# Gathers ahead of scatters, a bfloat16 table, sums inside the experts' stage, and eight unread products

## The diff under test

Four things change. The table's operands are bfloat16. After the table TensorE waits for the gate and up weights and makes eight products of 128 x 512 whose results nobody reads. In the experts' stage a gather is placed ahead of the scatter of the tile four before it, and waits only for the turn that frees its buffer (there are still two). The last stage is dissolved into the experts' stage: SyncE waits for the scatters there, and VectorE adds after its last tile.

```diff
+IDLE_PRODUCTS = 8
...
-        rows = m.sb("row_of_pick", [P, PICKS, P])
-        value = m.sb("value_of_pick", [P, PICKS, 2, TILES])
+        rows = m.sb("row_of_pick", [P, PICKS, P], BF16)
+        value = m.sb("value_of_pick", [P, PICKS, 2, TILES], BF16)
...
             mm.then_inc(table_done, 1)
+            pe.wait_ge(w_in, 16 * 2 * EXPERTS)
+            for _ in range(IDLE_PRODUCTS):
+                pe.matmul(ps[:, 7, :], allones[:], wg[:, 0, 0, 0:512], start=True, stop=True)
...
+        @block.sync
+        def _(sp):
+            for s in range(2):
+                sp.wait_ge(y_out[s], 16 * (TILES // 2))
+            for t in range(NT):
+                sp.dma_start(picks[:, t], y_rows.rearrange("(k n q) e -> n q k e", k=TOPK, q=P)[t]).then_inc(pick_in[t], 16)
+            for t in range(NT):
+                sp.wait_ge(added[1], t + 1)
+                sp.dma_start(out[t * P:(t + 1) * P], r[:, t]).then_inc(stored, 16)
+            sp.wait_ge(stored, 16 * NT)
+
         @block.gpsimd
         def _(pool):
+            def ahead(t):
+                if t < TILES:
+                    pool.wait_ge(xt_done, t - 1)
+                    gather(pool, x, x_rows, of_slot, t, x_in)
+
+            ahead(2)
+            ahead(3)
             for t in range(TILES):
-                if t + 2 < TILES:
-                    pool.wait_ge(xt_done, t + 1)
-                    gather(pool, x, x_rows, of_slot, t + 2, x_in)
+                ahead(t + 4)
                 pool.wait_ge(y_ready, t + 1)
                 pool.indirect_dma_start(y_rows, bass.IndirectOffsetOnAxis(ap=of_slot[:, 1, t:t + 1], axis=0), y[:, t % 2], None,
                                         bounds_check=PICKS * P - 1, oob_is_err=False).then_inc(y_out[t % 2], 16)
-            for s in range(2):
-                pool.wait_ge(y_out[s], 16 * (TILES // 2))
...
             for t in range(NT):
-                dve.wait_ge(y_in[t], 16)
+                dve.wait_ge(pick_in[t], 16)
                 for k, w in enumerate((w_hi, w_lo)):
                     if k:
                         dve.wait_ge(added[0], t + 1)
-                    dve.scalar_tensor_tensor(out=r[:, t], in0=y[:, t, k], scalar=w[:, t:t + 1],
+                    dve.scalar_tensor_tensor(out=r[:, t], in0=picks[:, t, k], scalar=w[:, t:t + 1],
                                              in1=r[:, t], op0=ALU.mult, op1=ALU.add).then_inc(added[k], 1)
```

More of the change, by code:

```diff
@@ L1373, in gather, with experts_stage @@
                             bounds_check=NT * P - 1, oob_is_err=False).then_inc(x_in[t % 2], 16)
-def experts_stage(nc, ps, wg, wu, wd, w_in, wd_in, tile_expert, of_slot, x, x_in, x_rows, y_rows, ident):
+def experts_stage(nc, ps, wg, wu, wd, w_in, wd_in, tile_expert, of_slot, x, x_in, x_rows, y_rows, ident,
+                  r, w_hi, w_lo, out):
     HALF = HID // 2
@@ L1390, in experts_stage @@
         y_out = [m.sem(f"y_out{s}") for s in range(2)]
+        picks = m.sb("y_picks", [P, NT, TOPK, E])
+        added = [m.sem("added_hi"), m.sem("added_lo")]
+        pick_in = [m.sem(f"pick_in{t}") for t in range(NT)]
+        stored = m.sem("out_stored")
         block = m.stack.enter_context(nc.Block())
@@ L1626, in build @@
                          w_hi, w_lo, tile_expert, of_slot, x, x_in, x_rows, ident)
-            experts_stage(nc, ps, wg, wu, wd, w_in, wd_in, tile_expert, of_slot, x, x_in, x_rows, y_rows, ident)
-        combine_stage(nc, h_all, w_hi, w_lo, y_rows, out)
+            experts_stage(nc, ps, wg, wu, wd, w_in, wd_in, tile_expert, of_slot, x, x_in, x_rows, y_rows, ident,
+                          h_all, w_hi, w_lo, out)
 def host_layout(np, bf16, inp):
```

## The computation

```python
def _moe(x, w_router, wg, wu, wd):
    xf = x.reshape(-1, E)
    probs = jax.nn.softmax(xf @ w_router, axis=-1)
    topw, topi = jax.lax.top_k(probs, TOP_K)                    # 2 of 8
    topw = topw / jnp.sum(topw, axis=-1, keepdims=True)
    combine = jnp.sum(jax.nn.one_hot(topi, NUM_EXPERTS) * topw[..., None], axis=1)
    g = jax.nn.silu(jnp.einsum('td,xdh->txh', xf, wg))          # E 256, HIDDEN 704
    u = jnp.einsum('td,xdh->txh', xf, wu)
    eo = jnp.einsum('txh,xhd->txd', g * u, wd)
    return jnp.einsum('txd,tx->td', eo, combine)
...
y = h + _moe(_rmsnorm(h, g2), w_router, wg, wu, wd)
```

## Baseline

| what | us |
|---|---|
| median of 3 runs (862.48 to 868.11) | 862.6 |
| the profiled execution's own time | 865.28 |
| its span in the profile | 863.5 |
| busy: TensorE / VectorE / ScalarE / GpSimd | 667.4 / 367.7 / 291.3 / 370.1 |
| DMA wait for x_tile ahead of the turn's weight loads, 30 times | 22.4 |
| TensorE's wait "issue" ahead of the down products, 23 times | 10.8 |
| last scatter starts | 841.88 |
| loads of the last stage start | 848.55 |

### One profiled run, no edit

One profiled execution on the slowest core, in us unless ns is written; L12 is line 12 of the kernel. 1 busy time (PEld: TensorE's weight loads), 2 busy tenths in 40 slices (PEclk: granted clock), 3 DMA queues, 4 the chain that ended last, 5 costly groups with the idle time before them and its releaser, 6 DMA issues. The chain is left out here.

```text
span 863.5 us, 13381 instructions
## 1 busy us (share of the span) xinstructions
PE 667.4 (77%) x4620; PEld 421.1 (49%) x4621; DVE 367.7 (43%) x759; ACT 291.3 (34%) x603; POOL 370.1 (43%) x350
## 2 busy tenths in 40 slices
PE   5988668887887874596788884447999999999880
PEld 4655323333333333374577764434665665666550
DVE  2577746455555563534666745360111111111114
ACT  1443535445555555500445433102222122212210
POOL 4566669788988980025566600001221122112210
PEclk9999969799999996698899987557999999999995
DMA  8365379999999940000000004970000000000105
GB/s 291 101 164 137 99 183 222 223 216 228 215 215 215 216 91 20 1 1 19 1 2 0 0 0 159 435 294 19 23 32 24 24 20 29 25 24 23 25 6 183
DMA packets 47028, 90.73 MB, mean 105 GB/s; under 512 B 17733, under 2 KB 35302, under 8 KB 41992
## 3 DMA queue, kind: packets, MB, share of 16 engines
q1 hardware_dynamic: 43048, 82.94, 35.9%
q0 software_dynamic: 2496, 5.91, 2.2%
q10 hardware_dynamic: 1440, 1.31, 0.4%
HBM read 76.24 MB, written 13.50 MB: 104 GB/s over the span
## 5 line engine op out<-in xcount | busy, mean ns | idle before, releaser
L557 POOL TENSOR_TENSOR new_state<-beta,state 128x1024 f32<-128x1024 f32 x76 | 178.7, 2365 | 33.6 <-DMA beta<-beta_rows 21.6
L603 DVE TENSOR_TENSOR new_state<-new_state,ps 128x1024 f32<-128x1024 f32 x76 | 92.8, 1221 | 86.1 <-PE ps L635 50.8
L564 ACT ACTIVATE state<-new_state 128x1024 f32<-128x1024 f32 x76 | 80.3, 1057 | 100.9 <-DVE new_state L603 100.9
L1410 POOL DMA_INDIRECT y_rows<-y_tile,token_and_pick_of_slot x26 | 26.4, 1015 | 196.4 <-DVE y_tile L1518 196.4
L1456 PE MATMUL ps<-expert_wd,hiddenT 128*128 (+1 forms) x312 | 79.0, 395 | 11.9 <-issue 10.8
L1512 DVE TENSOR_TENSOR hidden<-ps,gate 128x352 f32<-128x352 f32 x52 | 27.3, 524 | 140.1 <-ACT gate L1496 140.1
L635 PE MATMUL ps<-delta,keys_turned 32*128 32x256 f32 x608 | 58.1, 450 | 33.3 <-DVE delta L598 33.1
L1443 PE MATMUL ps<-expert_wg,xT_tile 128*128 x208 | 71.6, 467 | 0.6 <-ACT xT_tile L1480 0.6
L1456 PEld LDWEIGHTS ps<-expert_wd,hiddenT 128*128 128x128 f32 (+1 forms) x312 | 55.1, 189 | 31.6 <-issue 26.1
L1443 PE MATMUL ps<-expert_wu,xT_tile 128*128 x208 | 70.4, 462 | 0.0
L1372 POOL DMA_INDIRECT x_tile<-x_rows,token_and_pick_of_slot x26 | 26.9, 1036 | 96.9 <-DVE token_and_pick_of_slot L1363 85.7
(11 more groups left out here) (215 smaller groups left out, 1116.7 us busy)
## 6 DMA issues: line engine op xcount, KB each, us to landing
beta<-beta_rows SPq DMA_DIRECT2D x38, 1024.0 KB, 15.7
expert_wd<-in_wd SPq DMA_DIRECT2D x1, 6144.0 KB, 35.4
expert_wg<-in_wg SPq DMA_DIRECT2D x8, 704.0 KB
expert_wu<-in_wu SPq DMA_DIRECT2D x8, 704.0 KB
beta_rows<-betas SPq DMA_DIRECT2D x40, 128.0 KB, 2.3
tok_x<-in_xT SPq DMA_DIRECT2D x10, 384.0 KB, 4.5
y_picks<-y_rows SPq DMA_DIRECT2D x10, 256.0 KB, 4.9
v_rows<-v_parts SPq DMA_DIRECT2D x10, 192.0 KB, 2.2
```

The lines of the kernel that those rows point to most:

```text
L557: pool.tensor_tensor(Tb[a][:], beta[t % AHEAD][:, HALF * W * a:HALF * W * (a + 1)], S[a][:], ALU.mult).then_inc(t_ready[a], 1)
L564: act.activation(S[a][:], Tb[a][:], ACT.Tanh).then_inc(s_ready[a], 1)
L603: dve.tensor_tensor(tb, tb, ps[:, U:U + HALF, W * a:W * a + W], ALU.subtract).then_inc(a_ready[a], 1)
```

## A guess before measuring

TensorE was taken to set the pace in the experts' stage, waiting once per tile for gathered tokens. 23.9 + 2.5 + 2.3 + 2.5 = 31 us off 862.6 gave 831 us, 8 in 10 between 825 and 840.

## Timing with the edit

New time over old: 0.9563, so faster.

| | before | after |
|---|---|---|
| median of 4 runs (range), us | 864.34 (862.48 to 868.11) | 828.14 (824.85 to 838.39) |
| the profiled execution's own time / its span, us | 865.28 / 863.5 | 826.86 / 824.7 |
| ratio of the times, 95% interval | | 0.9563, 0.9506 to 0.962 |

The ratio is a gain of 33 to 43 us. The run of 838.39 us is left out of the ratio, as one in the slower state. The median before is of four runs here; ahead of the prediction it was of three (862.6 us).

What follows compares the result with a forecast made beforehand.

Steps and rivals of the forecast that it cites:

- The cycle: Experts' stage, tile 2 to tile 25: gathers issued early take 1.04 us off each of 23 cycles, 23.9 us.
- the small stop behind the turn: TensorE in the experts' stage: it should vanish with the wait; if it stays (10.8 us over the stage), 842 us.
- The table and the stage's end: Before the first turn: table 5.6 us earlier, unread products may hold the stage's end, TensorE starts near 584.5, 2.5 us gained.
- The clock: Tile 0: the eight unread products raise TensorE's clock beforehand and remove the slow part, 2.3 us gained.
- The sums in the experts' stage: Kernel's tail: merging the sums removes a stage's end between the last scatter and the loads, about 2.5 us of 6.7.
- The way to not faster: Experts' stage: denser work halves the clock for 66 us, giving 864 us; within 1% 0.04, slower by over 1% 0.01.

## Looking back

### Why the prediction was right, and where its terms were not

The forecast was 831 us (825 to 840) and the kernel took 828.14 us, ratio 0.9563 (0.9506 to 0.962). **The main cause is the order on GpSimd.** In the kernel before, the gather of a tile stood behind the scatter of the tile three before it, so it was issued late and TensorE's weight loads waited for tokens in each of the 23 cycles from tile 2 to tile 25 (17.0 us in all). With the gathers ahead, and nothing else changed, these cycles fell from 222.55 to 196.57 us and the kernel from 862.06 to 839.49 us; with all of the change but this order the stretch was 222.59 us and the kernel took 856.77 us against 863.37. With the gathers early, none of the other parts moved this stretch by a hundredth.

- *The cycle: 23 x 1.04 = 23.9 us,* the whole difference between a cycle of the loop (9.68 us) and the one that ran on tokens gathered early (8.64 us). Right in mechanism, 2.1 us short: measured 25.98. That early cycle, tile 1's, begins with a slower first product group (1.45 us instead of 1.35); in the loop a cycle takes 196.57 / 23 = 8.55 us. That the small stop behind the turn, 10.8 us over the stage, would go with the wait was right: after the change no such stop is in TensorE's waits, and with the gathers put back it returns with 10.9 us. By the waits that the trace names on the products alone (5.4 us for the tokens, 10.8 us for the stop) the gain would be 16.2 us; the difference of whole cycles was the better measure.
- *The table and the stage's end: 2.5 us.* The size was right (the first turn of tokens came 17.55 us behind VectorE's first row for the table before, 15.26 after: 2.29), the reason was wrong, so that the size came out is luck. The prediction had the table ready 5.6 us earlier and let the end of the eight unread products hold the stage's end. They end at 575.84 and TensorE then stands for 3.30 us. What ate the table's gain is the first gather: it starts at 574.05, 4.4 us behind the table's last step, because the tokens' rows on their way to DRAM land that late beside the weights (23.7 us in the median from issue to landing). The stage's end in turn held the first turn until the second gather's tokens had landed: in seven of the eight traced versions, all but the one with the float32 table, the turn starts 0.5 to 0.6 us behind that landing. With the down weights held back until those rows had landed, the rows took 11.0 us, the gather came right behind the table, and the first turn 1.62 us earlier (both gathers then took longer to land, the second 4.6 us instead of 2.9). The products do hold the stage's end when the table is late: with a float32 table the turn follows them by 0.45 us and comes 4.4 us later than in the changed kernel. The Trainium skill, "DMA: Bandwidth & Descriptors", section "Issuing engines are not separate DMA queues", says that transfers started by different engines share the same DMA engines and interleave; the 23.7 and 11.0 us agree.
- *The clock: 2.3 us, "they should remove tile 0's slow part".* This step failed. The price was about right (1.8 us: 18.49 before against 16.65 at full clock), its removal was not. Tiles 0 and 1, from the first turn to tile 2's first product, took 18.49 us before and 18.36 after; the changed kernel without the products took 19.49. They take 16.64 us with the float32 table and 16.65 us with the down weights held back, where TensorE stood only 0.45 and 1.88 us between the products and the first turn. The windows of the changed kernel show the loss: busy times of TensorE, its weight load, VectorE, ScalarE and GpSimd, then the granted clock, DMA share and GB/s.

```profile
570.50:575.80 5.30, 5.30 (x13) 2.09 (x11) 0.72 (x3) 0.00 (x0) 1.44 (x2) 1.00 0.21 73
575.80:579.10 3.30, 0.05 (x1) 0.00 (x0) 0.00 (x0) 0.00 (x0) 0.87 (x1) 1.00 0.27 79
579.10:584.00 4.90, 4.27 (x9) 2.49 (x10) 0.00 (x0) 1.67 (x2) 1.00 (x1) 0.65 0.08 27
```

  The products do raise the clock to full speed (1.00), TensorE then stands for 3.3 us, and in the 4.9 us behind that pause the clock is at half speed for most of the time (0.65 in the mean). The Trainium skill, "TensorE: Matmul & The Clock Gate", section "Loop structure matters more than you think", gives as the bad pattern a loop with a long wait for a DMA between the products, in which TensorE goes cold. Here a single pause, behind a stage's end that a gather held, agrees with 0.65.
- *The sums in the experts' stage: 2.5 us* for the stage's end that falls away between the last scatter and the loads. Right in mechanism, half in size: from tile 25's first product to the end it took 35.43 us before, 30.63 after, 4.80 us less; with the sums put back into a stage of their own, 35.38. From the last scatter to the loads it is 6.67 us with a stage's end between them and 2.13 without. The prediction let 4.2 of the 6.7 us stay and gave no reason for that share; what stays is the landing of the scatter, 2.1 us from its start with the stage's end and without.
- *The way to not faster, a lower clock in the denser stretch,* did not occur: from 597.5 to 794 us of the changed kernel TensorE is busy all the time and its granted clock is 1.00, as this row of windows shows for the first of it (columns as above). So the 8.55 us of a cycle are now TensorE's own work.

```profile
597.50:650.00 52.50, 52.50 (x223) 36.41 (x222) 8.85 (x18) 13.23 (x32) 12.91 (x13) 1.00 0.09 29
```

So 23.9 + 2.5 + 2.3 + 2.5 = 31 was met by 26.0 + 2.3 + 0.1 + 4.8 = 33.2 us: one term empty, one double. That these errors nearly cancel is luck. The two profiled executions differ by more, 863.5 - 824.7 = 38.8 us of span; the other 5.6 us stand ahead of VectorE's first row for the table (569.48 against 563.88), in code that the change doesn't touch and that took 563.88 to 571.73 us in eight traced versions. What makes that spread was not tried, so 33 us is what the change is shown to give, and the gain of 33 to 43 us by whole times has this spread in it.

### What to carry to other kernels

A queue that issues both loads and stores in program order, as GpSimd's does here, ties each load to the store ahead of it; put the load ahead as soon as its buffer is free, and size the gain by comparing whole cycles with one whose input came early, not by adding the waits that the trace names. Products that are only there to keep TensorE's clock up are worth little when a pause follows them: with 0.45 and 1.88 us behind them the first two tiles took 1.7 us less than with pauses of 3.25 to 3.50 us. Look at what will stand between them and the real ones, here a stage's end that itself waits for a DMA behind the weights. When a step on the way to a DMA is made shorter, look up what else that DMA waits for: here the table came 5.6 us earlier and the gather only 2.3 us.

### What the runs showed of the hardware that had not been expected

- The end of a stage cost 4.54 us between the last scatter and the loads (6.67 against 2.13 us from start to start). At the end of the router's stage the first turn stood only 0.45 us behind the last product (float32 table) or 0.5 to 0.6 us behind the second gather's landing (the other versions), so it is no fixed price. How much of the 4.54 us is the engines' meeting and how much the start of the next program was not separated.
- Tile 0's turn, behind a stage's end, followed the landing of the second gather, whose tokens are tile 1's: beside the down weights that landing took 1.7 us more (4.6 against 2.9), and the turn still came 0.6 us behind it.
- TensorE's clock held at 1.00 behind pauses of 0.45 and 1.88 us, and in the three runs with products and pauses of 3.25, 3.30 and 3.50 us tiles 0 and 1 took 1.7 us longer.
- The same 23 cycles took 196.57 us in six traces of different programs, while the unchanged code ahead varied by 7.85 us. Its attention part had a granted clock of 0.77 (from 405 to 450 us) in the trace with the latest row_of_pick and 0.89 in the one with the earliest; in between the order doesn't hold, so this is a hint and not a cause.
